# Two blocks of a two-layer transformer kernel made one: output projection, norm and expert scores inside the block of the dense part

## The diff under test

The second block goes; its work is given to the `ffn` block of the dense part as hooks (`front`). Projections of groups 0 and 1 are issued back to back, gate-up of unit 0 comes after group 1's norm transposes, and group 3's projection, the norms of groups 2 and 3, their queries and all scores come among units 0 to 3. The divisions (`normed`) of sequence 1, but for the last half-tile, move into the end of the attention block, and the last context store is halved. The choice of the experts starts at unit 3 in place of unit 0, with two steps there, and in its rank part the multiplication goes to GpSimd. The keys are laid out with zeros, so that a score takes 2 matmuls of 128 columns in place of 4 of 64.

```diff
+                        for i in range(2):
+                            dve.wait_ge(s_cst[i], STORED * (NV // 2 - 1))
+                        for g in range(GB, NG):
+                            normed(g, link, (0,))
+                        dve.wait_ge(s_cst[0], STORED * (NV // 2))
+                        dve.wait_ge(s_last[0], STORED)
+                        normed(GB, link, (1,))
...
-                    with nc.Block() as block:
...
-                            dve.wait_ge(s_wo, 32)
...
-                            normed(GB, link).then_inc(s_cn, 1)
...
-                                ln_stats(g, link)
-                                if g == 0:
-                                    normed(GB + 1, link).then_inc(s_cn, 1)
-                                ln_rows(dve, g, s_ln, 3)
...
+                def front_tensor(pe, u):
...
+                    if u == 0:
+                        pe.wait_ge(s_wo, 32)
+                        projected(0, 0)
+                        projected(1, 2)
+                        back(0, 4)
+                        projected(2, 0)
+                        back(1, 6)
+                        turned(0, 4)
+                        pe.wait_ge(s_add, 4)
+                        back(2, 6)
+                        pe.wait_ge(s_w, 32)
+                        query(0, 2)
+                        pe.wait_ge(s_hhi, 1)
+                        turned(1, 4)
+                        pe.wait_ge(s_low, 1)
+                    elif u == 1:
+                        pe.wait_ge(s_cn, 1)
+                        pe.wait_ge(s_add, 6)
+                        projected(3, 6)
+                        query(1, 3)
+                        pe.wait_ge(s_hhi, 2)
+                        turned(2, 4)
+                        back(3, 6)
+                        pe.wait_ge(s_qe, 2)
+                        pe.wait_ge(s_low, 2)
+                    elif u == 3:
+                        turned(3, 6)
+                        pe.wait_ge(s_hhi, 3)
+                        query(2, 4)
...
+                def front_down(pe, n):
...
+                    if n == 0:
+                        pe.wait_ge(s_h, NG)
...
+                        for n in range(TB):
+                            scores(n)
+                        pe.wait_ge(s_rea, TB // 2)
+                    elif n == 1:
+                        pe.wait_ge(s_red, TB // 2)
...
+                    if at == 0:
...
+                        add(0, 4)
+                        statistics(0)
+                        ln_rows(dve, 0, s_ln, 3)
+                        add(1, 6)
+                        statistics(1)
+                        add(2, 6)
+                        ln_rows(dve, 1, s_ln, 3)
+                        dve.wait_ge(s_last[1], STORED)
+                        normed(GB + 1, link, (1,)).then_inc(s_cn, 1)
+                        statistics(2)
+                        ln_rows(dve, 2, s_ln, 3)
+                    elif at == 1:
+                        add(3, 6)
+                        statistics(3)
+                    elif at == 2:
+                        ln_rows(dve, 3, s_ln, 3)
...
-                RANKS = 12
...
+                ROUTE, RANK = 3, 9
...
-                        link(nc.vector.tensor_tensor(eq[:, :, :], bc(idf[:, t, 1, :], 1, NKEY), bc(iota, 2, TOPK),
-                                                     ALU.is_equal))
-                        link(nc.vector.tensor_tensor(eq[:, :, :], eq[:, :, :], bc(rank, 1, NKEY), ALU.mult))
-                        link(nc.vector.tensor_reduce(ud[:, t, NA:], eq[:, :, :], AX.X, ALU.add))
...
+                    for k in ((0, 1) if u == ROUTE else (u - ROUTE + 1,) if u > ROUTE else ()):
...
+                    if RANK - 1 <= u < RANK - 1 + NT:
+                        t = u - (RANK - 1)
+                        if t >= 2:
+                            dve.wait_ge(s_rank, t - 1)
+                        nc.vector.tensor_tensor(eqs[t % 2], bc(idf[:, t, 1, :], 1, NKEY), bc(iota, 2, TOPK),
+                                                ALU.is_equal).then_inc(s_cmp, 1)
+                    if RANK <= u < RANK + NT:
+                        t = u - RANK
+                        dve.wait_ge(s_eq, t + 1)
+                        nc.vector.tensor_reduce(ud[:, t, NA:], eqs[t % 2], AX.X, ALU.add).then_inc(s_rank, 1)
...
+                def ranks(pool, u):
+
+                    t = u - (RANK - 1)
+                    if 0 <= t < NT:
+                        pool.wait_ge(s_cmp, t + 1)
+                        nc.gpsimd.tensor_tensor(eqs[t % 2], eqs[t % 2], bc(rank, 1, NKEY), ALU.mult).then_inc(s_eq, 1)
...
+                ffn("i", 1, PAIRS1, a["mlp"], False, raw_in_mlp, i_homes, side=(route_act, route_dve, ranks),
+                    prepare=prepare, kept_out=h_t,
+                    front={"sync": front_sync, "tensor": front_tensor, "down": front_down, "scalar": front_scalar,
+                           "vector": front_vector, "gpsimd": front_gpsimd})
```

More of the change, by code:

```diff
@@ L291, in _ @@
                                     front["sync"](sp, 1)
-                            with sp.Fori(0, (pairs - 3 - straight) // 3) as it:
-                                for q in range(3):
-                                    load(b, it * 3 + (3 + straight + q), q)
+                            turns = (pairs - 3 - straight) // 3
+                            if turns:
+                                with sp.Fori(0, turns) as it:
+                                    for q in range(3):
+                                        load(b, it * 3 + (3 + straight + q), q)
                             for q in range(3 + 3 * ((pairs - 3) // 3), pairs):
@@ L412, in step @@
                                                u + (b * units - 2))
+                            if front and b == 0 and isinstance(u, int) and u == LAG:
+                                front["scalar"](act, 5, None)
                             act.wait_ge(s_gu, u + (b * units + 1))
@@ L482, in step @@
                             elif not isinstance(u, int) or u >= 1:
+                                if front and b == 0 and isinstance(u, int) and u == LAG:
+                                    front["vector"](dve, 6)
                                 inter_lo(b, u + (-1), (s - 1) % 6)
@@ L543, in straight @@
                                 weigh(b, u, u % 6, 32 * (b * n_slot[(u // 2) % 3] + u // 6 + 1))
+                            if side:
+                                side[2](pool, b * units + u)
                         if front:
@@ L1183, in build, with store_last, normed @@
         STORED = 16 * 2 * HQ
-        def normed(g, link):
+        s_last = [sem("f_last0"), sem("f_last1")]
+        cx = raw[:, :, :].rearrange("p q n -> p (q n)")[:, 0:2 * SEQ].rearrange("p (a n) -> p a n", a=2)
+        def store_last(engine, half, heads=range(HQ)):
+            v, b, cols = NV - 1, BATCH - 1, slice(half * GW, (half + 1) * GW)
+            for h in heads:
+                u = (v * HQ + h) % HEADS
+                at = slice((u % TB) * HD, (u % TB + 1) * HD)
+                for dst, r in ((cxt, 32 * h), (zb, 32 * h + HD)):
+                    engine.dma_start(dst[at, u // TB, b * SEQ + half * GW:b * SEQ + (half + 1) * GW].bitcast(F32),
+                                 cx[r:r + HD, v % 2, cols]).then_inc(s_last[half], 16)
+        def normed(g, link, halves=range(KC)):
             cols = slice(g * GW, (g + 1) * GW)
-            for k in range(KC):
+            for k in halves:
                 last = nc.vector.reciprocal(h_t[:, k, cols], zb[:, k, cols].bitcast(F32))
             link(last)
-            for k in range(KC):
+            for k in halves:
                 last = nc.vector.tensor_tensor(h_t[:, k, cols], cxt[:, k, cols].bitcast(F32), h_t[:, k, cols],
@@ L1337, in _ @@
                                 rows(v + 1)
-                        store(NV - 1)
+                        sp.wait_ge(s_cx, 2 * NV - 1)
+                        store_last(sp, 0)
                     @block.gpsimd
@@ L1626, in build @@
             sel_b = sb(keep, "sel_b", [P, NEXP], BF16)
-            us = sb(keep, "us", [P, NT, NA + NKEY + 1])
-            ud = sb(keep, "ud", [P, NT, NA + NKEY])
+            chosen = sb(keep, "chosen", [P, NT, 2 * (NA + NKEY) + 1])
+            flat_chosen = chosen[:, :, :].rearrange("p t n -> p (t n)")
+            us = flat_chosen[:, 0:NT * (NA + NKEY + 1)].rearrange("p (t n) -> p t n", t=NT)
+            ud = flat_chosen[:, NT * (NA + NKEY + 1):].rearrange("p (t n) -> p t n", t=NT)
+            qr = flat_chosen[:, 0:T]
@@ new lines, in build @@
+                wq = sb(mid, "wq_r", [P, KC, R1])
+                keys = sb(mid, "keys", [P, 2, 2 * NKEY])
+                out_t = sb(mid, "att_out_t", [P, 2, KC, GW])
+                bg = sb(mid, "bias_gate", [P, KC, BATCH])
+                s_w, s_emb, s_bg, s_o, s_gate, s_tr, s_add, s_cn, s_ln, s_lnt, \
+                    s_h, s_hhi, s_low, s_q, s_qe, s_r, s_rea, s_red = [sem(f"g_{n}") for n in
```

(203 more changed lines are left out.)

208 lines of the change are left out of this document (9 added, 199 removed).

## What the kernel has to compute

```python
ctx = ctx.transpose(0, 2, 1, 3).reshape(b, n, D_OUT)
return ctx @ W_out + b_out                            # second output projection
...
x = x + ga * attention
h = _layernorm(x, axis=-1) * (1 + cb) + sb            # norm
...
queries = (hidden_states @ W_q).reshape(2, n, RETRIEVAL // 2)
routing = jnp.einsum('tnd,tdk->tnk', queries, keys)   # expert scores: 2 x 64 keys a token
scores2, idx2 = jax.lax.top_k(routing, TOP_K)         # then the 8 best of the 8 x 8 sums, softmax
...
mlp = jax.nn.silu(x @ gate_w) * (x @ up_w) @ down_w   # dense part, inner width 1024
return mlp.reshape(b, s, h) + experts_states
```

## The kernel as it stood

| what | value |
|---|---|
| median of 3 runs | 1364.78 us (1362.02 to 1366.36) |
| profiled execution, its span | 1361.05 us, 1359.3 us |
| busy: PE, DVE, ACT, POOL | 1241.9, 812.7, 589.4, 472.0 us |
| DVE product of a unit (L475), mean | 687 ns |
| last matmul of attention ends | 1060.8 us |
| second block's matmuls | 1067.1 to 1126.0 us |
| first gate-up, first down product of the dense part | 1129.4, 1142.3 us |

### Its profile

One profiled execution on the slowest core, in us unless ns is written; L12 is line 12 of the kernel. 1 busy time (PEld: TensorE's weight loads), 2 busy tenths in 40 slices (PEclk: granted clock), 3 DMA queues, 4 the chain that ended last, 5 costly groups with the idle time before them and its releaser, 6 DMA issues. The chain is left out here.

```text
span 1359.3 us, 18268 instructions
## 1 busy us (share of the span) xinstructions
PE 1241.9 (91%) x5944; PEld 858.2 (63%) x5944; DVE 812.7 (60%) x1732; ACT 589.4 (43%) x1091; POOL 472.0 (35%) x335
## 2 busy tenths in 40 slices
PE   6999999999999999999998968898998478999887
PEld 5866888888888788888886512322332146778665
DVE  6477754444444344444456767777775556888565
ACT  2322543333333333333334425776777253433453
POOL 3101355555555455555563231111111134322000
PEclk9999989999999999999999969999999888999899
DMA  4000344443331544433320450232310301110001
GB/s 153 28 34 1 91 130 113 113 108 108 108 108 54 145 110 112 112 114 108 110 70 23 146 166 10 77 80 75 74 19 17 87 0 47 33 49 24 1 15 47
DMA packets 49308, 102.67 MB, mean 76 GB/s; under 512 B 8660, under 2 KB 21716, under 8 KB 49244
## 3 DMA queue, kind: packets, MB, share of 16 engines
q1 hardware_dynamic: 49244, 101.87, 26.7%
HBM read 88.52 MB, written 8.93 MB: 72 GB/s over the span
## 5 line engine op out<-in xcount | busy, mean ns | idle before, releaser
L475 DVE TENSOR_TENSOR q_t<-q_t,ps 128x512 f32<-128x512 f32 x132 | 90.7, 687 | 229.6 <-ACT q_t L416 227.1
L1564 DVE CUSTOM_DVE_ANT_0 masked<-ps,causal 128x128 f32<-128x128 f32 (+7 forms) x256 | 184.4, 756 | 54.6 <-PE ps L1385 53.9
L531 POOL TENSOR_TENSOR wqkv<-q_t,v_tok 128x512 f32<-128x512 f32 x132 | 200.1, 1530 | 28.2 <-DVE q_t L475 17.4
L521 POOL TENSOR_TENSOR d_w_lo<-raw,d_w_hi 128x768 fp32r<-128x768 f32 x66 | 122.4, 1855 | 240.2 <-ACT d_w_hi L389 240.2
L467 DVE TENSOR_TENSOR wqkv_lo<-wqkv,wqkv_hi 128x512 fp32r<-128x512 f32 x132 | 154.5, 1171 | 66.8 <-ACT wqkv_hi L395 66.8
L311 PE MATMUL ps<-h_hi,d_w_hi 128*128 128x512 f32 x528 | 166.7, 396 | 3.3 <-POOL d_w_lo L521 1.5
L311 PE MATMUL ps<-h_lo,d_w_hi 128*128 128x512 f32 x528 | 166.1, 395 | 0.0
L311 PE MATMUL ps<-h_hi,d_w_lo 128*128 128x512 f32 x528 | 165.9, 394 | 0.0
L1544 ACT ACTIVATE xn<-ps 128x512 f32<-128x512 f32 (+3 forms) x256 | 117.3, 512 | 58.3 <-PE ps L1405 56.5
L389 ACT CAST d_w_hi<-raw 128x768 fp32r<-128x768 f32 x66 | 55.0, 833 | 195.0 <-PE ps L324 192.9
L311 PEld LDWEIGHTS ps<-h_hi,d_w_hi 128*128 128x128 f32 x528 | 98.7, 188 | 27.3 <-POOL d_w_lo L521 3.4
(11 more groups left out here) (252 smaller groups left out, 2116.0 us busy)
## 6 DMA issues: line engine op xcount, KB each, us to landing
v_tok<-router_weights_t SPq DMA_DIRECT2D x132, 256.0 KB, 3.9
raw<-in_moe SPq DMA_DIRECT2D x66, 384.0 KB, 4.2
qk<-qk_parts SPq DMA_DIRECT2D x72, 128.0 KB, 2.7
qk_parts<-parts SPq DMA_DIRECT2D x16, 384.0 KB, 2.7
raw<-in_mlp SPq DMA_DIRECT2D x16, 384.0 KB, 3.2
h_t<-qk_parts SPq DMA_DIRECT2D x24, 128.0 KB, 2.7
x_tok<-in_x SPq DMA_DIRECT2D x4, 512.0 KB, 8.4
h_hi<-raw SPq DMA_DIRECT2D x32, 64.0 KB, 2.3
```

The lines of the kernel that those rows point to most:

```text
L475: nc.vector.tensor_tensor(prod[:, s % 3, :], sg[:, s % 3, :], ps[:, 2 * (s % 2) + 1, :], ALU.mult).then_inc(s_t, 1)
L521: nc.gpsimd.tensor_tensor(w_lo[:, slot, :], raw[:, slot, :], w_hi[:, slot, :].bitcast(F32), ALU.subtract).then_inc(s_wlo, 1)
L531: nc.gpsimd.tensor_tensor(inter[:, s % 3, :], prod[:, s % 3, :], wbc[:, s // 2, (s % 2) * GW:(s % 2 + 1) * GW], ALU.mult).then_inc(s_int, 1)
L1564: nc.vector.tensor_tensor_reduce(masked[:, at % 2, 0:k], ps[:, bank:bank + 2, :].rearrange("p a n -> p (a n)")[:, 0:k], causal[:, SEQ - k: ...
```

## Expected

Bound by a latency chain through all engines up to the dense part, then by full TensorE with VectorE nearly as full. 17 us gained less 8 us given back is 9 us: 1356 us, between 1347 and 1365 us.

## On the chip

The kernel now needs 1.5% less time.

The changed kernel takes 1342.98 us (median of 4 runs, 1341.34 to 1345.84) against 1364.28 us: a ratio of 0.9851, with a 95% interval of 0.9827 to 0.9875, 21.3 us less. The profiled execution took 1341.34 us, with a span of 1339.6 us.

What follows compares the result with a forecast made beforehand.

Steps and rivals of the forecast that it cites:

- 17 us gained ahead of the first down product: From attention's end into the dense part: first down product near 1125 us in place of 1142.3 us, 17 us gained on TensorE.
- 8 us given back behind it: Dense part, from unit 3: the choice of experts begins only some 9 us sooner, VectorE holds TensorE; 7 to 8 us lost.
- nothing further on: Behind the part where VectorE holds TensorE: TensorE alone sets the pace, so none of the 9 us is lost.
- the start of the new head: First projection after attention, at 1067.1 us before: the forecast named no gain ahead of it.
- VectorE's work in units 3 to 13: Dense part, all steps of the expert choice: 59 us of VectorE against 46 us of TensorE, holding TensorE until about unit 15.
- operations keep their old durations: Chain up to the first down product: waits followed with old durations, gate-up of unit 0 near 1095 us, scores near 1124 us.
- The direction: Whole kernel: faster by over 0.3% with chance 0.75, within 0.3% with 0.15, slower with 0.10.
- the length of the new head: From the first projection, 1067.1 us before, to the first down product, estimated near 1125 us in place of 1142.3 us.
- The strongest way to the other side: Longer in-order queues chain the hooks: first down product near 1140 us, VectorE's crowding costs 8 us and more, 1370 us; slower 0.10.

## Looking back

### Why the prediction was right in direction and too small in size

**The main cause.** The kernel became 21.3 us faster because the first down product of the dense part comes 61.0 us after the end of attention in place of 81.5 us. Undone one at a time, three parts of the change cost: the halved last store 7.5 us, the gate units among the token groups 7.1 us, the earlier divisions 2.9 us. At the first down product these are 6.7, 7.8 and 3.2 us, 17.7 of the 20.5 us; no two of them were undone at once, so that they add up is not shown. The other 3 us were not taken apart. The old trace shows one more price that is gone, 3.45 us in which TensorE, at the start of the dense part's own block, waited for the low part of the first weights from GpSimd.

**Where the sum failed.** The forecast was 17 us gained ahead of the first down product, 8 us given back behind it, nothing further on. The traces, whose spans differ by 19.7 us where the medians differ by 21.3 us, have 20.5 us gained, 4.1 us given back and 1.1 us gained further on. Two steps failed: the forecast held the start of the new head for unchanged, which was worth 5.3 us of gap, and it made VectorE's work in units 3 to 13 too long and let it hold TensorE there. A third, that operations keep their old durations, was wrong too; its two errors nearly cancelled and left the head 2.1 us longer than forecast.

**The direction, and the length of the new head: right, the latter by luck.** The forecast followed the waits with old durations and put 58 us between the first projection (1067.1 us) and the first down product (1125 us); the trace has 60.0 us. But it is made of two errors. Up to gate-up of unit 0 the forecast had 28 us and the trace 22.2 us; of this 2.1 us are the clock, at which the first 16 projections ran faster behind the short gap, and the rest was not taken apart. From there to the first down product it had 30 us and the trace 37.8 us, because the norm rows of groups 2 and 3 took 4.9 and 5.5 us and not 1.4 us each: the new order sets GpSimd operations beside them. (Group 1's rows, 3.4 us, stand ahead of gate-up of unit 0.) With GpSimd made to wait for the norm rows, every row operation took 0.41 us again (the longest had been 2.43 us), that stretch 27.3 us, and the kernel 1333.3 us, 9.7 us less. That the durations of before hold in a new order was the step that failed here.

**The start of the head: missed.** The forecast named no gain ahead of the first projection, and its 17 us follow if that stays where it was. The trace of before had put the 6.3 us in front of the first projection down to TensorE's sequencer, which says no more than that a block began. What the block's end waited for stood in SyncE's queue: eight transfers of 64 KB, issued 0.63 us apart after the last context copy, and then the first issue of the new block. The first two rows here are the first and the last of the eight:

```profile
1061.48 0.51 SPq L1307 DMA_DIRECT2D h_hi<-raw  x1
...
1065.82 0.59 SPq L1307 DMA_DIRECT2D h_lo<-raw  x1
1067.06 0.40 SPq L1651 DMA_DIRECT2D wq_r<-in_wq_r  x1
```

In the changed kernel the first half of the columns is stored earlier, in eight transfers of 32 KB, and the second half in the new block, in eight more that two engines issue. The rows are the last of the earlier half and the first of the new block:

```profile
1049.63 0.59 SPq L1202 DMA_DIRECT2D h_lo<-raw  x1
1059.63 0.51 SPq L1202 DMA_DIRECT2D h_hi<-raw  x1
```

The gap is 0.96 us. Putting the store back whole brought the 6.30 us back, and 2.1 us more, since the projections behind the longer pause ran at a granted clock of 0.77 in place of 1.00. The Trainium skill, "DMA: Bandwidth & Descriptors", section "Rules for kernel authors", says that spreading transfers over issuing engines helps only by saving the sequencer's issue time. This trace agrees that issue time is a price: two queues issued four each from 1059.6 us on, the last at 1061.7 us. What the second queue alone is worth was not tried.

**The part given back: too large, and by another path.** The forecast charged VectorE 59 us for the units 3 to 13, against 46 us of TensorE, had it hold TensorE until about unit 15, and took back 8 us. The dense part grew by 4.1 us, from 128.5 to 132.6 us. In these units, from the first step of the choice to unit 13's last (1120.2 to 1177.6 us), VectorE was busy for 52.7 us; the mean of a low-part subtraction there, 0.84 us, is near the 0.88 us charged, so most of the excess lies in the steps of the choice. And VectorE held TensorE no longer than before: the waits put down to it in the dense part are 4.1 us in all before and 2.3 us after. That it held no longer is due to the multiplication moved to GpSimd: with it back on VectorE the waits for VectorE came to 10.5 us and the dense part took 137.4 us, 8.9 us over the kernel before, and the kernel 7.0 us more.

What gave time back is one wait and the clock behind it. ScalarE had written the high part of the weights at 1152.1 us, but GpSimd subtracted for the low part only at 1157.1 us. Ahead of that in its queue stood a rank multiplication, which waited for VectorE's comparison. The timelines of ACT, DVE and POOL in the changed kernel:

```profile
1151.29 0.83 ACT L391 CAST i_w_hi<-raw 128x768 fp32r<-128x768 f32 x1 [4.48 <-PE ps L326]
```

```profile
1155.14 0.68 DVE L1970 TENSOR_TENSOR wo<-idf,consts 128x512 f32<-128x512 f32 x1
...
1156.33 0.67 DVE L479 TENSOR_TENSOR wqkv<-rzb,ps 128x512 f32<-128x512 f32 x1
```

```profile
1155.90 1.26 POOL L2002 TENSOR_TENSOR wo<-wo,consts 128x512 f32<-128x512 f32 x1 [3.02 <-DVE wo L1970]
1157.12 2.25 POOL L527 TENSOR_TENSOR i_w_lo<-raw,i_w_hi 128x768 fp32r<-128x768 f32 x1
```

TensorE stood for 3.99 us, from 1155.4 to 1159.4 us, and then ran 5.3 us at a granted clock of 0.50, for a unit that takes 2.8 us at 1.00. So the crowding reached TensorE through GpSimd's queue, but not for all of the wait: gate-up of this unit, unit 12, also needs VectorE's product of unit 10 (second row of DVE), which was done at 1157.0 us. The first 1.6 us would have been lost to VectorE as well; the last 2.4 us are GpSimd's alone. Together, the wait and its clock cost 6.5 us, and the shorter waits for VectorE give 1.9 us of it back, which makes 4.6 us against the 4.1 us measured. The run without GpSimd's multiplication shows that this wait goes; that an order of GpSimd's queue with the weights first would keep both gains wasn't tried.

**The strongest way to the other side: did not occur.** It was that longer queues would let each hook wait for the next and bring the first down product only near 1140 us. There are waits between the hooks, 13.2 us in all from the end of attention to the first down product (the idle times in front of TensorE's groups), but before there were 28.6 us of the same kind.

### What to carry to other kernels

A gap at the start of a block is read from what the engine that arrives last still has to do, here the queue that issues transfers; issue early what can be issued, and leave to the next block what only it needs. Work put into the waits of a latency chain is nearly free: here three gate-up products, 8.3 us of matmuls, cost the kernel 7 us when taken out of those waits, part of it through the lower clock after the longer pauses. Durations of before hold in a new order only for engines that don't meet new neighbours: look for what GpSimd will do beside VectorE, and at what a moved operation will stand in front of in its new queue.

### What the runs showed of the hardware that was not expected

- A VectorE scalar operation on 128x256 float32 takes 0.41 us alone and up to 2.43 us beside a GpSimd subtraction of 2.35 us: it waits about as long as that instruction lasts, and is not merely slowed in proportion. The Trainium skill, "SBUF — State Buffer", section "Who interferes with whom", says that VectorE in a two-port mode and GpSimd take a shared pair of ports for a whole instruction and the other blocks. The measured 2.43 us beside 2.35 us agrees; which mode the operation ran in no run here shows.
- The issue of one transfer of 64 KB on SyncE's queue takes 0.63 us from one to the next, so eight of them are 5 us, longer than the 2.3 us that one needs to land. Transfers of 32 KB were issued 0.63 us apart as well: half the size saved no issue time.
- After a pause of 0.96 us TensorE went on at a granted clock of 1.00; after 6.30 us the next 9.25 us had a mean of 0.77.
